# Gated cross-attention and expert layer on one core: both halves of the attention weights turned before they are weighted, twelve narrow heads on ScalarE, x normalised by GpSimd

## The chip, the core and the metric

The kernel runs on one core of a Trainium2 chip. The metric is the device time of one execution in microseconds (us), as the median of several runs; lower is better. The engines are TensorE (PE, with its weight loads as PEld), VectorE (DVE), ScalarE (ACT), GpSimd (POOL) and SyncE (SP), which here only issues transfers. Each runs its own instructions in order and waits for the others through semaphores.

## The reference

Per batch (64 of them, 128 tokens of width 128, 77 context rows, 16 heads of width 8):

```python
q = split_heads(layernorm(x) @ wq + bq); k = split_heads(ctx @ wk + bk); v = split_heads(ctx @ wv + bv)
logits = einsum('bhqd,bhkd->bhqk', q, k) / sqrt(dh) + (1.0 - mask) * -1e9
attn = softmax(logits, axis=-1) * group_prob[:, None, :, :]
out = einsum('bhqk,bhkd->bhqd', attn, v)          # heads joined again
x = x + tanh(g_xattn) * (out @ wo + bo)
# expert part, 32 experts of size 64, the 4 best of each token
gates = sigmoid(layernorm(x) @ expert_sel.T), kept for the top 4
x = x + tanh(g_ffn) * einsum('nef,efv->nv', relu(einsum('nd,edf->nef', xt, keys)) * gate_full, values)
```

## The kernel before

The program has two parts. The attention part works batch by batch. A function `step(t, ...)` exists for each engine and does at step t what that engine owes to several batches at once: the query and key projections of batch t+1, the logits and exponentials of batch t, the turned weights of batch t-1, the product with the values of batch t-2, the output projection of batch t-3. The order on each engine is the order in which `step` is written. The steps run from -3 to 66; some are written out, others are in loops of four. The expert part follows from about 368 us; it is not touched.

The 16 heads are four quads of four, each quad with its own PSUM bank for the logits (`bank_lg[r]`, 4 x 77 columns). A step goes like this:

- TensorE, `logits()`: four products of `kblk` with `qT` (line 379) and two mask products (lines 386, 391) write the four banks. They wait for `exp_done[0]` and `shifted` of the batch before, since its exponentials and additions read the same banks.
- VectorE: the maxima of quads 0 and 1 (line 959) and of 2 and 3 (line 976), negated. ScalarE: quads 0 and 1 go narrow, one exponential of 77 columns for each head with the maximum as bias and the sum taken along (line 673; the trace shows an ACTIVATE and the read of the accumulator for each). Then `exp_done[0]` is counted up. Quads 2 and 3 go wide: VectorE adds the maximum (line 995, twice 308 columns, into `soft`, then `shifted`), ScalarE takes one exponential of 616 columns (line 718, `exp_done[1]`), and VectorE sums them (line 951).
- The softmax weights need the factor `fside` (group_prob) and must be turned by TensorE for the product with the values. Of the 77 context rows, 64 are the main ones and 13 the rest. The second half of the heads (main rows) is turned unweighted (`turn_d`, line 425, into `bank_d`), and VectorE multiplies it by the turned factor `probT` on its way out of PSUM (line 983). The first half is weighted by GpSimd (`wmain`, line 1273), turned (`turn_p`, line 435, into `bank_p`) and copied out by ScalarE (line 680). The 13 rest rows of both halves are weighted by GpSimd (`wrem`, line 1280, twice).
- The reciprocal sums are spread to 128 columns by ScalarE (`rexp`, line 712) and turned; ScalarE copies the turned rest rows out (line 700, 256 columns) and the turned x and `rexp` in another copy (`ct`, line 704, 256 columns).
- x is normalised by ScalarE with scale and offset of each token (`xn`, line 686), three batches ahead.
- The values are projected by two products of 256 columns (line 412), since their weights are padded with zeros to strips of 32 columns for a head; VectorE adds the bias (line 1002).
- GpSimd also makes `vrem` (1289), `kblk` (1294), the mask (1298), `xb` (1302), the split of the expert weights (1312 to 1316), and in some steps the roots of the variances (`normal_part`).

SyncE reloads mask, `prob_g`, context and `probT` for later batches (`reload`), in this order, each after the batch that frees its slot.

The lines in which the wait for the logits is made:

```python
pe.wait_ge(q_ready, t + 1)
pe.wait_ge(kblk_ready, t + 1)
after(pe, exp_done[0], t)
after(pe, shifted, t)
```

## Time and profile before

| what | value |
|---|---|
| median of 3 runs | 726.12 us (725.09 to 726.22) |
| the profiled execution | 726.28 us, span 724.5 us |
| PE busy | 695.5 us (96%) |
| DVE busy | 601.3 us (83%) |
| POOL busy | 589.5 us (81%) |
| ACT busy | 537.7 us (74%) |
| granted TensorE clock, mean | 0.995 |

The shares are means over both parts. The rows further down give start, length in us, engine, line and operation, tile written <- tiles read, with partitions x elements and type. Instructions of one engine overlap, so their cost in a chain is the distance from one start to the next, not the length. "Idle" in square brackets is the time in which the engine stood before the instruction, with what released it.

### The profile page before, as it was taken

The numbers are of one execution on the slowest core, as the hardware profiler recorded it, in microseconds if no ns is written. First come the engines' busy times: TensorE is split into PE (matmuls) and PEld (weight loads), VectorE is DVE, ScalarE is ACT, GpSimd is POOL, SyncE is SP. The second block draws the span as 40 slices with busy tenths as digits, with TensorE's granted clock in tenths as the row PEclk, the third lists the DMA queues.
The fourth block names the chain that finished last, engine by engine and source line by source line (L and its number), as shares of the span: only waits on it lengthen the run. The fifth ranks groups of instructions, "written<-read, shape, count | busy, mean of one in ns | idle before, by whom it ended". The sixth has DMA issues, their size and how long they took to land.

```text
span 724.5 us, 21832 instructions
## 1 busy us (share of the span) xinstructions
PE 695.5 (96%) x5988; PEld 427.4 (59%) x5988; DVE 601.3 (83%) x1547; ACT 537.7 (74%) x1923; POOL 589.5 (81%) x881
## 2 busy tenths in 40 slices
PE   5898999999899999999999999999999999999997
PEld 4666777777677776677654444444444444444443
DVE  7899999998899999999978989776667776677753
ACT  5698999999899998999946555555555555655543
POOL 2668988889988989978868887887887887888885
PEclk9899999999999999999999999999999999999999
DMA  9422222222222222236408887998888988888983
GB/s 348 158 61 56 68 68 71 61 73 58 59 69 66 66 69 59 61 101 180 131 1 185 189 201 196 224 225 198 196 194 205 228 212 191 201 199 201 235 201 91
DMA packets 69703, 102.44 MB, mean 141 GB/s; under 512 B 16896, under 2 KB 52096, under 8 KB 69120
## 3 DMA queue, kind: packets, MB, share of 16 engines
q1 hardware_dynamic: 68624, 96.99, 54.3%
q10 hardware_dynamic: 1008, 4.59, 1.6%
q8 instruction: 34, 0.56, 0.3%
q14 instruction: 37, 0.30, 0.1%
HBM read 96.31 MB, written 5.24 MB: 140 GB/s over the span
## 4 chain that ended last, share of the span: by engine, by line
PE 57%; ACT 20%; DVE 10%; issue 6%; POOL 3%; DMA 2%; ACTq 1%; POOLq 0%; DVEq 0%; SPq 0%
ACT soft L673 12%; PE ps L572 8%; PE ps L573 7%; PE ps L574 7%; PE ps L588 7%; PE ps L590 7%; PE ps L589 7%; ACT xn L686 2%; PE ps L456 2%; DMA mask_in<-in_mask 2%; PE ps L379 2%; PE ps L435 1%; DVE negmax L976 1%; ACT qT L694 1%; ACT wT L680 1%
## 5 line engine op out<-in xcount | busy, mean ns | idle before, releaser
L1324 POOL TENSOR_TENSOR hid_lo<-hid,hid_hi 128x512 f16<-128x512 f32 x256 | 292.8, 1159 | 59.8 <-ACT hid_hi L772 48.1
L772 ACT CAST hid_hi<-hid 128x512 f16<-128x512 f32 x256 | 156.6, 617 | 152.2 <-DVE hid L1117 152.0
L1117 DVE SCALAR_TENSOR_TENSOR hid<-ps,gates_wide 128x512 f32<-128x512 f32 x256 | 176.1, 689 | 90.3 <-PE ps L574 65.6
L673 ACT ACTIVATE soft<-ps,negmax 128x77 f32<-128x77 f32 x512 | 169.4, 406 | 14.3 <-DVE negmax L959 13.8
L673 ACT ACTIVATION_READ_ACCUMULATOR soft<-ps,negmax 128x1 f32 x512 | 140.3, 286 | 0.0
L1273 POOL TENSOR_TENSOR wmain<-soft,prob_g 128x512 f32<-128x512 f32 x64 | 75.9, 1187 | 41.5 <-ACT soft L673 41.2
L572 PE MATMUL ps<-x_hi,keys_hi 128*128 128x512 f16 x256 | 97.2, 380 | 0.9 <-DVE x_all L971 0.9
L588 PE MATMUL ps<-hid_hi,values_hi 128*128 128x512 f16 x256 | 97.1, 379 | 0.2 <-POOL hid_lo L1324 0.2
L590 PE MATMUL ps<-hid_lo,values_hi 128*128 128x512 f16 x256 | 97.2, 380 | 0.0
L589 PE MATMUL ps<-hid_hi,values_lo 128*128 128x512 f16 x256 | 97.2, 380 | 0.0
L573 PE MATMUL ps<-x_lo,keys_hi 128*128 128x512 f16 x256 | 97.1, 379 | 0.0
L574 PE MATMUL ps<-x_hi,keys_lo 128*128 128x512 f16 x256 | 97.1, 379 | 0.0
L959 DVE TENSOR_REDUCE negmax<-ps 128x4 f32<-128x308 f32 x128 | 55.1, 473 | 9.4 <-PE ps L391 8.6
L1294 POOL TENSOR_TENSOR kblk<-kT,w 128x308 f32<-128x308 f32 x64 | 45.1, 704 | 21.6 <-DMA mask_in<-in_mask 11.2
L995 DVE TENSOR_TENSOR soft<-ps,negmax 128x308 f32<-128x308 f32 x128 | 54.7, 470 | 0.0
L379 PE MATMUL ps<-kblk,qT 32*128 32x308 f32 x512 | 51.9, 474 | 2.6 <-ACT soft L673 1.7
L976 DVE TENSOR_REDUCE negmax<-ps 128x4 f32<-128x308 f32 x128 | 54.4, 467 | 0.0
L951 DVE TENSOR_REDUCE sums<-soft 128x8 f32<-128x616 f32 x64 | 50.4, 788 | 4.2 <-ACT soft L718 1.6
L718 ACT ACTIVATE soft<-soft 128x616 f32<-128x616 f32 x64 | 49.0, 766 | 0.1
L1280 POOL TENSOR_TENSOR wrem<-soft,prob_g 128x104 f32<-128x104 f32 x128 | 48.2, 397 | 0.0
L435 PE MATMUL ps<-w,wmain 128*128 128x128 f32 x256 | 42.1, 288 | 2.5 <-DVE x_all L971 1.6
L680 ACT COPY wT<-ps 128x512 f32<-128x512 f32 x64 | 39.6, 618 | 6.3 <-PE ps L435 4.9
(188 smaller groups left out, 1523.2 us busy)
## 6 DMA issues: line engine op xcount, KB each, us to landing
gates_wide<-gates_dram SPq DMA_DIRECT2D x256, 256.0 KB, 7.3
mask_in<-in_mask SPq DMA_DIRECT2D x64, 128.0 KB, 2.1
ctxT<-in_ctx SPq DMA_DIRECT2D x64, 102.5 KB, 2.0
probT<-in_fsideT SPq DMA_DIRECT2D x64, 64.0 KB, 2.0
out<-keys_raw SPq DMA_DIRECT2D x16, 256.0 KB, 7.8
prob_g<-in_fside SPq DMA_DIRECT2D x64, 38.5 KB, 1.8
x_all<-in_x SPq DMA_DIRECT2D x1, 1280.0 KB, 16.1
keys_raw<-in_keys ACTq DMA_DIRECT2D x1, 1024.0 KB, 11.0
```

The costliest lines, as they stand in the source:

```text
L379: pe.matmul(ps[:, bank_lg[r], 0:4 * KEYS], qT[rows, p, :], kblk[rows, p].rearrange("p a b -> p (a b)"), start=True, stop=False)
L572: pe.matmul(o, keys_hi[:, w], x2_hi[:, p, :], start=True, stop=False)
L573: pe.matmul(o, keys_hi[:, w], x2_lo[:, p, :], start=False, stop=False)
L574: pe.matmul(o, keys_lo[:, w], x2_hi[:, p, :], start=False, stop=True).then_inc(u_done, 1)
L588: pe.matmul(o, values_hi[:, w], hid_hi[:, s, :], start=(f == 0), stop=False)
L589: pe.matmul(o, values_lo[:, w], hid_hi[:, s, :], start=False, stop=False)
L590: pe.matmul(o, values_hi[:, w], hid_lo[:, s, :], start=False, stop=(f == BLOCKS - 1)).then_inc(down_done, 1)
L673: v = act.activation(soft[:, p, h * KEYS:(h + 1) * KEYS], ps[:, bank_lg[r], (h - 4 * r) * KEYS:(h - 4 * r + 1) * KEYS], ACT.Exp, bias=negm ...
L772: act.copy(hid_hi[:, f % RING, :], hid[:, f % LAG, :]).then_inc(hhi_ready, 1)
L1117: dve.scalar_tensor_tensor(hid[:, f % LAG, :], ps[:, bank_u[f % UP], :], 0.0, gates_wide[:, f, :], ALU.max, ALU.mult).then_inc(hid_ready, 1)
L1273: pool.tensor_tensor(wmain[:].rearrange("p c (e k) -> p c e k", e=2), pairs(0)[:, :, KREM:KREM + P].rearrange("p c (e k) -> p c e k", e=2) ...
L1324: pool.tensor_tensor(hid_lo[:, f % RING, :], hid[:, f % LAG, :], hid_hi[:, f % RING, :], ALU.subtract).then_inc(hlo_ready, 1)
```

## The change

Five things change, all in the attention part.

1. Three quads go narrow on ScalarE (twelve heads), one goes wide. `exp_done[0]` is counted up after the twelfth head. VectorE adds and sums one quad (`SUMMED` = 12). `max_ready` has a semaphore for each quad.
2. The first half of the weights is turned unweighted too. VectorE multiplies it by `probT` out of PSUM, first thing in the step after. The `wmain` product on GpSimd and the copy on ScalarE fall away; `probT` and its semaphores have four slots.
3. GpSimd normalises x with two operations, four batches ahead, and spreads the reciprocal sums (`rexp`). It weights the rest rows of all heads at once.
4. The turned rest rows, x and `rexp` are copied out of PSUM by one copy of 512 columns into `wT`.
5. The values are projected without padding (two products of 64 columns), and VectorE puts them with two additions into the strips of `vmain`, which is zeroed once.

With them, the roots of group 4 are made in twelve steps of two operations (`normal_slice`) instead of four, and the steps from 28 to 63 are all written out.

```diff
@@ sizes
+SUMMED = 12
+VCOLS = HALF * DH
+W1_COLS = 3 * VCOLS + 5 * P
...
@@ SyncE
-                load_gT(k + 2, p)
+                load_gT(k + 2, (slot + 2) % RING4)
@@ TensorE
-                    pe.matmul(o[:, 0:P], wq_sb[:], ct[:, up, 0:P], start=True, stop=True)
+                    pe.matmul(o[:, 0:P], wq_sb[:], xnT[:, up, :], start=True, stop=True)
...
-                        last = pe.matmul(ps[rows, bank_v, 0:HALF * STRIP], ctxT[:, slot, KREM:KREM + KMAIN], wv_st[:, e, :], start=True, stop=True)
+                        last = pe.matmul(ps[rows, bank_v, 0:VCOLS], ctxT[:, slot, KREM:KREM + KMAIN], wv_main[:, e, :], start=True, stop=True)
...
-                    pe.wait_ge(w_ready, u + 1)
+                    pe.wait_ge(exp_done[0], u + 1)
...
-                        last = pe.transpose(ps[:, bank_p, c * P:(c + 1) * P],
-                                            wmain[:, c, :], ident[:])
+                        first = PAIR * c + KREM
+                        last = pe.transpose(ps[:, bank_p, c * P:(c + 1) * P], soft[:, up, first:first + P], ident[:])
@@ ScalarE
-                if batch(t - 2):
-                    act.wait_ge(p_done, t - 1)
-                    after(act, pv_done, t - 3)
-                    act.copy(wT[:, p, 0:4, :].rearrange("p c k -> p (c k)"), ps[:, bank_p, :]).then_inc(p_copied, 1)
-                if batch(t + 3):
+                if isinstance(t, int) and t <= 0:
...
-                if batch(t - 2):
-                    after(act, oT_ready, t - 3)
-                    act.copy(wT[:, p, 8:10, :].rearrange("p c k -> p (c k)"), ps[:, bank_c, 0:2 * P])
                 if batch(t + 2) or batch(t - 2):
+                    if batch(t - 2):
+                        after(act, oT_ready, t - 3)
                     after(act, qk_done, min(t + 1, B) if isinstance(t, int) else t + 1)
-                    cols = slice(0 if batch(t + 2) else P, 2 * P if batch(t - 2) else P)
-                    act.copy(ct[:, p, cols], ps[:, bank_c, 2 * P + cols.start:2 * P + cols.stop]).then_inc(ct_copied, 1)
+                    cols = slice(0 if batch(t - 2) else 2, 4 if batch(t - 2) else 3)
+                    act.copy(wT[:, p, 8 + cols.start:8 + cols.stop, :].rearrange("p c k -> p (c k)"),
+                             ps[:, bank_c, cols.start * P:cols.stop * P]).then_inc(ct_copied, 1)
                 if batch(t):
                     after(act, rsum_ready, t - 1)
                     after(act, w_ready, t - 1)
+                    after(act, p_done, t - 1)
+                    after(act, d_done, t - 1)
                     exponentials(0)
-                if batch(t - 1):
-                    act.wait_ge(rsum_ready, t)
-                    after(act, ct_done, t + 3)
-                    act.copy(rexp[:], rsum[:, q, :, None].broadcast_to([P, H, DH])).then_inc(rexp_ready, 1)
                 first_group(t)
                 if batch(t):
-                    exponentials(1).then_inc(exp_done[0], 1)
+                    exponentials(1)
+                    exponentials(2).then_inc(exp_done[0], 1)
                     act.wait_ge(shifted, t + 1)
-                    o = soft[:, p, HALF * KEYS:H * KEYS]
+                    o = soft[:, p, SUMMED * KEYS:H * KEYS]
                     act.activation(o, o, ACT.Exp).then_inc(exp_done[1], 1)
@@ VectorE
+                if batch(t - 2):
+                    dve.wait_ge(p_done, t - 1)
+                    after(dve, pv_done, t - 3)
+                    dve.tensor_tensor(wT[:, p, 0:4, :], ps[:, bank_p, :].rearrange("p (c k) -> p c k", c=4),
+                                      probT[:, (slot - 2) % RING4, None, :].broadcast_to([P, 4, P]), ALU.mult).then_inc(p_copied, 1)
...
-                    for r in range(2, 4):
-                        v = dve.tensor_tensor(heads_of(soft[:, p, 4 * r * KEYS:4 * (r + 1) * KEYS]),
-                                              heads_of(ps[:, bank_lg[r], 0:4 * KEYS]),
-                                              negmax[:, p, 4 * r:4 * r + 4, None].broadcast_to([P, 4, KEYS]), ALU.add)
+                    v = dve.tensor_tensor(heads_of(soft[:, p, SUMMED * KEYS:H * KEYS]), heads_of(ps[:, bank_lg[3], 0:4 * KEYS]),
+                                          negmax[:, p, SUMMED:H, None].broadcast_to([P, 4, KEYS]), ALU.add)
                     v.then_inc(shifted, 1)
...
-                    dve.tensor_tensor(vmain[:, q, :], ps[:, bank_v, 0:HALF * STRIP], bv_st[:], ALU.add).then_inc(vmain_ready, 1)
+                    for e in range(2):
+                        rows = slice(KMAIN * e, KMAIN * e + KMAIN)
+                        v = dve.tensor_tensor(free_dims(vmain[rows, q, DH * e:DH * e + 1], (2 * STRIP, HALF // 2), (STRIP + 2 * DH, 2), (1, DH)),
+                                              spots(ps[rows, bank_v, 0:VCOLS]), spots(bv_main[rows, :]), ALU.add)
+                    v.then_inc(vmain_ready, 1)
@@ GpSimd
-                    pool.wait_ge(exp_done[0], t)
+                    pool.wait_ge(exp_done[1], t)
                     pool.wait_ge(g_ld[q], used(-1) * 16)
...
+                    pool.tensor_tensor(wrem[:, 0:H * KREM].rearrange("p (c e k) -> p c e k", e=2, k=KREM),
+                                       free_dims(soft[:, q, :], (PAIR, HALF), (KREM + P, 2), (1, KREM)),
+                                       prob_g[:, q, None, None, KMAIN:KEYS].broadcast_to([P, HALF, 2, KREM]), ALU.mult).then_inc(w_ready, 1)
...
+                    pool.tensor_tensor(rexp[:], rsum[:, q, :, None].broadcast_to([P, H, DH]), ones[:].rearrange("p (h d) -> p h d", d=DH),
+                                       ALU.mult).then_inc(rexp_ready, 1)
...
+                    pool.wait_ge(xn_ready, t + 4)
+                    pool.wait_ge(ct_done, t + 3)
+                    pool.tensor_tensor(xn[:, p, :], x_all[:, b, :].rearrange("p o d -> p (o d)"),
+                                       rstd1[:, b].broadcast_to([P, D]), ALU.mult).then_inc(xs_ready, 1)
+                    pool.wait_ge(xs_ready, t + 1)
+                    pool.tensor_tensor(xn[:, p, :], xn[:, p, :], offset1[:, b].broadcast_to([P, D]), ALU.add).then_inc(xn_ready, 1)
```

The step of ScalarE in the steps before the loop, before the change (names in brackets are the semaphores it waits for; `soft` are the weights, `wT` the turned ones, `ct` the turned x and `rexp`):

```order
L680 COPY wT<-ps 128x512 [waits pv_done,p_done]
L686 ACTIVATE xn<-x_all,offset_all,rstd_all 128x128 [waits ct_done]
L691 ACTIVATE kT<-ps,w 128x90 [waits kblk_ready,qk_done]
L694 ACTIVATE qT<-ps,bias_qs 128x128 [waits lg_done3]
L700 COPY wT<-ps 128x256 [waits oT_ready,ct_done]
L704 COPY ct<-ps 128x256 [waits qk_done]
L673 ACTIVATE soft,sums<-ps,negmax 128x77 [waits max_ready0,w_ready,rsum_ready]
L673 ACTIVATE soft,sums<-ps,negmax 128x77 x3
L712 COPY rexp<-rsum 128x128 [waits ct_done,rsum_ready]
L673 ACTIVATE soft,sums<-ps,negmax 128x77 [waits max_ready1]
L673 ACTIVATE soft,sums<-ps,negmax 128x77 x3
L718 ACTIVATE soft<-soft 128x616 [waits shifted]
```

and with the change:

```order
L689 ACTIVATE kT<-ps,w 128x90 [waits kblk_ready,qk_done]
L692 ACTIVATE qT<-ps,bias_qs 128x128 [waits lg_done3]
L701 COPY wT<-ps 128x512 [waits qk_done,oT_ready,ct_done]
L675 ACTIVATE soft,sums<-ps,negmax 128x77 [waits d_done,p_done,max_ready0,w_ready,rsum_ready]
L675 ACTIVATE soft,sums<-ps,negmax 128x77 x3
L675 ACTIVATE soft,sums<-ps,negmax 128x77 [waits max_ready1]
L675 ACTIVATE soft,sums<-ps,negmax 128x77 x3
L675 ACTIVATE soft,sums<-ps,negmax 128x77 [waits max_ready2]
L675 ACTIVATE soft,sums<-ps,negmax 128x77 x3
L715 ACTIVATE soft<-soft 128x308 [waits shifted]
```

Three of the six short operations between the wide exponential and the first narrow one are gone, one more quad stands ahead of the wide exponential, and this is now 308 wide.

The step of GpSimd before the change:

```order
L1273 TENSOR_TENSOR wmain<-soft,prob_g 128x512 [waits p_done,g_ld0,exp_done0]
L213 REGISTER_ALU
L1280 TENSOR_TENSOR wrem<-soft,prob_g 128x104 [waits ct_done]
L1280 TENSOR_TENSOR wrem<-soft,prob_g 128x104 [waits exp_done1]
L1289 TENSOR_TENSOR vrem<-vrem_m,bv_rem 128x128 [waits pv_done,vremm_ready]
L1291 ISA
L1294 TENSOR_TENSOR kblk<-kT,w 128x308 [waits lg_done3,k_copied,mask_ld0]
L1298 TENSOR_SCALAR mask<-mask_in 128x256
L1302 ISA [waits x1_ready]
L1302 TENSOR_TENSOR xb<-x_all,bo_g 128x128
```

and with the change:

```order
L1275 TENSOR_TENSOR wrem<-soft,prob_g 128x208 [waits ct_done,g_ld1,exp_done1]
L1283 TENSOR_TENSOR vrem<-vrem_m,bv_rem 128x128 [waits pv_done,vremm_ready]
L1288 TENSOR_TENSOR kblk<-kT,w 128x308 [waits lg_done3,k_copied,mask_ld1]
L1292 TENSOR_SCALAR mask<-mask_in 128x256
L1297 TENSOR_TENSOR rexp<-rsum,ones 128x128 [waits ct_done,rsum_ready]
L1301 ISA [waits x1_ready]
L1301 TENSOR_TENSOR xb<-x_all,bo_g 128x128
L1311 REGISTER_ALU
L1313 ISA [waits ct_done,xn_ready]
L1313 TENSOR_TENSOR xn<-x_all,rstd_all 128x128
L1316 REGISTER_ALU [waits xs_ready]
L1316 TENSOR_TENSOR xn<-xn,offset_all 128x128
```

`wmain` is gone, all of the step now starts behind `exp_done1`, and `rexp` and the two `xn` operations stand behind `kblk` and the mask.

## Rows read from the trace of the kernel before

**Rows 1.** Busy time of each engine in two stretches, with granted clock and DMA.
```profile
50.00:100.00 50.00, 46.27 (x573) 34.49 (x570) 48.56 (x148) 46.73 (x216) 42.79 (x98) 1.00 0.24 64
200.00:250.00 50.00, 50.00 (x629) 37.72 (x618) 46.76 (x126) 50.00 (x233) 43.27 (x87) 1.00 0.26 69
```

**Rows 2.** Timeline of ScalarE over one step (start, length, engine, line, out<-in).
```profile
206.25 0.79 ACT L718 ACTIVATE soft<-soft 128x616 f32<-128x616 f32 x1
206.87 0.64 ACT L680 COPY wT<-ps 128x512 f32<-128x512 f32 x1
207.34 0.57 ACT L686 ACTIVATE xn<-x_all,offset_all,rstd_all 128x128 f32 x1
207.74 0.40 ACT L691 ACTIVATE kT<-ps,w 128x90 f32<-128x90 f32 x1
...
208.72 0.44 ACT L673 ACTIVATE soft<-ps,negmax 128x77 f32<-128x77 f32 x1
...
209.93 0.42 ACT L712 COPY rexp<-rsum 128x128 f32<-128x128 f32 x1
...
211.40 0.79 ACT L718 ACTIVATE soft<-soft 128x616 f32<-128x616 f32 x1
```

**Rows 3.** Timelines of steps 53 and 31, around the logits (square brackets: idle time, releaser).
```profile
303.69 0.24 ACT L673 ACTIVATION_READ_ACCUMULATOR soft<-ps,negmax 128x1 f32 x1
...
304.18 0.80 PE L379 MATMUL ps<-kblk,qT 32*128 32x308 f32 x8 [0.34 <-ACT soft L673]
...
184.92 0.80 PE L379 MATMUL ps<-kblk,qT 32*128 32x308 f32 x8
...
185.68 0.62 PE L391 MATMUL ps<-eyes,mask 128*128 128x256 f16 x4
...
186.00 0.86 DVE L959 TENSOR_REDUCE negmax<-ps 128x4 f32<-128x308 f32 x2 [0.80 <-PE ps L391]
...
186.60 0.33 ACT L673 ACTIVATE soft<-ps,negmax 128x77 f32<-128x77 f32 x1 [0.43 <-DVE negmax L959]
```

**Rows 4.** Timeline of VectorE in step 7, from maximum to maximum.
```profile
59.37 0.85 DVE L959 TENSOR_REDUCE negmax<-ps 128x4 f32<-128x308 f32 x2
...
61.21 0.68 DVE L983 TENSOR_TENSOR wT<-ps,probT 128x512 f32<-128x512 f32 x1
61.81 0.85 DVE L995 TENSOR_TENSOR soft<-ps,negmax 128x308 f32<-128x308 f32 x2
62.58 0.41 DVE L1002 TENSOR_TENSOR vmain<-ps,w 128x256 f32<-128x256 f32 x1
...
63.52 0.79 DVE L951 TENSOR_REDUCE sums<-soft 128x8 f32<-128x616 f32 x1
64.23 0.47 DVE L959 TENSOR_REDUCE negmax<-ps 128x4 f32<-128x308 f32 x1
```

**Rows 5.** Groups of GpSimd from 200 to 250 us (busy, mean ns, idle before).
```profile
L1273 POOL TENSOR_TENSOR wmain<-soft,prob_g 128x512 f32<-128x512 f32 x10 | 11.8, 1184 | 6.5 <-ACT soft L673 6.5
L1280 POOL TENSOR_TENSOR wrem<-soft,prob_g 128x104 f32<-128x104 f32 x20 | 7.4, 393 | 0.0
...
L1313 POOL TENSOR_TENSOR scaled<-values_raw,scale_w 128x128 f32<-128x128 f32 x3 | 1.2, 395 | 0.0
```

**Rows 6.** Timeline of ScalarE: line 718 in steps 8, 29, 32, 43, 56 and 63.
```profile
67.77 0.79 ACT L718 ACTIVATE soft<-soft 128x616 f32<-128x616 f32 x1
...
176.93 0.79 ACT L718 ACTIVATE soft<-soft 128x616 f32<-128x616 f32 x1
...
195.95 0.79 ACT L718 ACTIVATE soft<-soft 128x616 f32<-128x616 f32 x1
...
252.60 0.79 ACT L718 ACTIVATE soft<-soft 128x616 f32<-128x616 f32 x1
...
325.23 0.79 ACT L718 ACTIVATE soft<-soft 128x616 f32<-128x616 f32 x1
...
360.66 0.72 ACT L718 ACTIVATE soft<-soft 128x616 f32<-128x616 f32 x1
```

154 lines of the change are left out of this document (96 added, 58 removed).

## Prediction, made before the changed kernel ran

> **What bounds the kernel now.** The span falls into an attention part, 64 batches in 67 overlapping steps until about 368 us, and an expert part after it, which the change leaves alone. The attention part is where every edit lies, so I read it in this order: the busy time by stretch, one whole step of ScalarE, a step in which TensorE had to wait for ScalarE, a step of VectorE that ran without a gap, GpSimd's groups, and the same exponential from step to step.
>
> In an undisturbed stretch of 50 us TensorE and ScalarE show no idle time, VectorE 93% and GpSimd 87% [rows 1]. All four are nearly full, and the step repeats every 5.15 us: the wide exponential of line 718 starts at 206.25 and again at 211.40 [rows 2]. Start to start, ScalarE's step is: the wide exponential 0.62, the copy of line 680 0.47, the normalisation of line 686 0.40, the two projections' copies and the two 256-wide copies 0.98, four heads of line 673 1.21, and the copy of line 712 with four more heads 1.47. That is the whole 5.15. With heads at 1.21 for four, 0.26 is left for line 712 and for a short wait before the wide exponential.
>
> Behind this lies a loop that the reader must see, because it is what I think decides. TensorE's logits of a batch go into the four banks that the exponentials of the previous batch read. So they wait for `exp_done[0]` (line 375). The loop is: last narrow exponential of a batch, logits of the next batch, VectorE's first maximum, first narrow exponential of the next batch. Now it runs over eight heads, and ScalarE's wide exponential and its six copies fill the time in which the logits and maxima come.
>
> The trace has each piece in a step where the receiving engine did wait. TensorE stood 0.34 us for line 673, and its logits began at 304.18, 0.49 after the last accumulator read began at 303.69 [rows 3]. From the first logit matmul (184.92) to the mask matmul of line 391 it is 0.76, from there to the maximum of line 959, for which VectorE had waited, 0.32, and from the maximum to the first exponential, for which ScalarE had waited, 0.60 [rows 3]. Together 0.49 + 1.68 = 2.17 us from the last read of one batch to the first exponential of the next.
>
> **The change, part by part.**
>
> *ScalarE.* It loses line 680 (0.47), line 686 (0.40) and the 0.26 of line 712 with its wait. It gains four narrow heads (1.21). The wide exponential shrinks from 616 to 308 elements: its price lies between one narrow head (0.30, a quarter of 1.21) and 0.62 [rows 2], and I take 0.40, near the middle since 308 is halfway. The two copies of 256 become one of 512; line 680 has that size at 0.47, so I cost this at nothing. Work per step: 5.15 - 0.47 - 0.40 - 0.26 - 0.22 + 1.21 = 5.01. By work alone ScalarE would gain 0.14 a step.
>
> *The loop.* `exp_done[0]` now comes after twelve heads. From the first exponential to the beginning of the last accumulator read it is 3 x 1.21 less the 0.09 between such a read and what follows it, so 3.54. The loop closes after 3.54 + 2.17 = **5.71 us**. With eight heads (2 x 1.21 - 0.09 = 2.33) and at most 0.26 for line 712 it is now no more than 4.76. Today it has 0.39 or more to spare under 5.15; then it is the longest thing in the step. ScalarE will stand idle for 5.71 - 5.01 = 0.70 before the first exponential. Nothing queued behind the logits on TensorE is late through it, since all of TensorE moves with it. For the bounds: the read is 0.24 long there, and if it is 0.1 longer after twelve heads in a row, the signal comes that much later; if the 0.49 holds some of TensorE's own time (the stall proper was 0.34), 0.1 may go. So 5.60 to 5.82, and I take 5.71, the rows' own sum.
>
> *VectorE.* A gapless step took 59.37 to 64.23, 4.86 us [rows 4]. It gains the multiplication of the other half, which by line 983 is 0.60. The sum over four heads instead of eight saves half of line 951's 0.71, and one of the two additions of line 995 saves half of 0.77. The values' addition of line 1002 (256 elements, 0.41 long) becomes two of 64 elements on half the rows: between nothing and 0.41 each, so -0.4 to +0.4, and I take 0, since a quarter of the elements in two pieces lies between. New step: 4.86 + 0.60 - 0.36 - 0.38 = 4.72, and 0.2 more where two statistics run. It hides under 5.71. If the loop did not bind, VectorE would still fit under ScalarE's 5.01.
>
> *GpSimd.* 43.27 us in 50 [rows 1] are 4.46 a step. Out go `wmain` (1.18) and two `wrem` (0.39 each) [rows 5]. In come one `wrem` of 208 elements, between 0.39 (104 elements) and 1.18 (512), by a line through both 0.60; `rexp`, of 128 elements, and two operations on `xn` of 128 each. Line 1313 is such a product with a broadcast column at 0.40 [rows 5]. The second `xn` waits for the first through a semaphore, for which I add 0.1. Sum: 4.46 - 1.96 + 0.60 + 3 x 0.40 + 0.1 = 4.40. Hidden under 5.71, with 1.3 to spare. `rexp` is made behind `kblk` and the mask in GpSimd's order, and TensorE needs it only as the last turn of its step, so its later place costs nothing in an undisturbed step.
>
> *The root of the variances* (group 4) is spread over twelve steps. Before, it held the steps up: from 176.93 to 195.95 three steps took 19.02, which is 3.57 over 3 x 5.15 [rows 6]. With two small operations a step GpSimd stays at about 5.2, so the stalls go.
>
> *The rest.* TensorE's two value matmuls shrink from 256 to 64 columns, its turns keep their number, and it idles then, so I cost this at 0. The first weights are fewer bytes, which can only bring the start forward; 0. `probT` gets four slots, since its batch is now read one step later; its load is still issued two batches ahead.
>
> **The sum.** From step 8 to the last, line 718 goes from 67.77 to 360.66: 55 steps in 292.89 us [rows 6]. Changed: 55 x 5.71 = 314.1. In the stretch from 252.60 to 325.23, 13 steps now take 72.63, 5.68 over 13 x 5.15, because VectorE works on the expert gates and ScalarE on three more copies [rows 6]. VectorE's 1.0 of slack will take in most of its share, but the three copies lie inside the twelve heads, in the loop. I leave 2.2 of the 5.68 (bounds 0 and 5.7). So 316.3, or +23.4. Steps 0 to 7 hold VectorE's statistics and wait for loads; where VectorE sets the pace they win its 0.14, where nothing else holds them they rise to 5.71, and `rexp` now stands behind `kblk`, which waits there for its mask: +1.5, between -1 and 8 x 0.56 = +4.5. The tail after the last batch: 0, within 1 either way. The profiled execution took 726.28, which is 0.16 above the median of the runs. 726.28 + 23.4 + 1.5 = **751.2**, so 751.
>
> **The rivals.**
>
> *ScalarE's work stays the limit (faster).* If the logits came early enough, the step would be 5.01. That takes off 55 x 0.14 = 7.7, the 3.6 of the roots and about 3 of the gates: 712. For it speaks that ScalarE shows no idle time now and loses work. It needs 2.17 to be 1.61 or less to be even with today's step, and all steps in which an engine waited say otherwise. 0.06.
>
> *The loop binds, but shorter.* If a part of the 2.17 overlaps (the signal comes before the read's end, the banks' maxima are picked up earlier), the step is 5.3 to 5.5 and the time 729 to 740. 0.06.
>
> *GpSimd becomes the limit.* Its new operations have no row of their own. They would have to cost 1.3 more than 4.40, for instance 0.8 for each `xn` and `rexp`, to reach 5.71; each 0.1 beyond adds 5.5 us. At 6.0 a step it is 767. 0.05.
>
> *TensorE's clock falls.* TensorE will now stand for about a fifth of each step. Between 50 and 100 us it was busy 46.27 of 50, with several late steps, and its granted clock stayed at 1.00, the 2.4 GHz level [rows 1]. At the lower level, 1.2 GHz, the 0.76 of the logits and what follows up to the maximum would double: at least 0.8 a step more, 795 us. 0.03. The Trainium skill, "TensorE: Matmul & The Clock Gate", section "HAM oscillation — how this bites in real kernels", says that an array which pauses again and again between bursts can swing between the two levels; by that rule this rival is the case, and rows 1 speak against it only for smaller pauses than these.
>
> **How the numbers follow.** The forecast has 0.80. Its own bounds are 55 x 0.11 = 6 for the loop, 3 for the start and 2 to 3 for the gates, which do not all fall on one side: 743 to 759. I give 742 to 760, which leaves out the faster rival, the clock, and most of the other two, under 2 in 10 together. About 0.2% (1.5 us) is what a measurement of this kernel can tell from no change. Faster by more than that only by the first rival: 0.06. The same only where the loop is just as long as today's step: 0.02. Slower: 0.92.
>
> **What would show it.** Right: line 718's successor (line 715) every 5.7 us in the undisturbed steps; ScalarE idle by about 0.7 before the first exponential of each batch, released by VectorE's maximum; TensorE waiting for ScalarE's line 675 before the logits; granted clock 1.00; VectorE and GpSimd with about a microsecond of idle time a step; steps 30 to 32 no longer than the others. Wrong: a step of 5.0 to 5.2 with ScalarE full (first rival), GpSimd without a gap, or a clock below 1.00. The weakest steps are the 0.49 from read to logits and the +1.5 of the start.

## The result and the profile after

The changed kernel took **754.07 us**, the median of its runs (750.6 to 754.53), beside 726.17 us for the kernel before on the same chip. The ratio is 1.038, with a 95% interval of 1.034 to 1.041: **slower**, as forecast (751.0, range 742 to 760). The profiled run took 753.81 us, of which the span is 752.0.

I read the profile in the order of the prediction. First the busy time by stretch, which answers to [rows 1]. The columns are the stretch, its length, the busy time of TensorE, its weight loads, VectorE, ScalarE and GpSimd (with instructions), the granted clock and DMA.

```profile
50.00:100.00 50.00, 41.09 (x515) 33.58 (x514) 44.79 (x143) 40.99 (x227) 37.52 (x96) 0.93 0.22 57
200.00:250.00 50.00, 41.74 (x563) 34.30 (x561) 42.79 (x125) 44.41 (x248) 40.94 (x101) 1.00 0.23 60
```

Between 200 and 250 us TensorE and ScalarE showed no idle time before; now every engine stands for at least 5.5 us of 50, at the same clock. A stretch that becomes slower while all its engines become emptier is held by waits, not by the work of one engine. ScalarE's timeline of one step shows its part of it (it answers to [rows 2]):

```profile
204.13 0.27 ACT L675 ACTIVATION_READ_ACCUMULATOR soft<-ps,negmax 128x1 f32 x1
204.23 0.52 ACT L715 ACTIVATE soft<-soft 128x308 f32<-128x308 f32 x1
204.58 0.40 ACT L689 ACTIVATE kT<-ps,w 128x90 f32<-128x90 f32 x1
204.79 0.44 ACT L692 ACTIVATE qT<-ps,bias_qs 128x128 f32<-128x128 f32 x1
205.04 0.66 ACT L701 COPY wT<-ps 128x512 f32<-128x512 f32 x1
206.33 0.33 ACT L675 ACTIVATE soft<-ps,negmax 128x77 f32<-128x77 f32 x1 [0.62 <-DVE negmax L956]
...
209.86 0.26 ACT L675 ACTIVATION_READ_ACCUMULATOR soft<-ps,negmax 128x1 f32 x1
209.95 0.52 ACT L715 ACTIVATE soft<-soft 128x308 f32<-128x308 f32 x1
```

TensorE's and VectorE's timelines between the read at 204.13 and the head at 206.33 answer to [rows 3]:

```profile
204.65 0.80 PE L379 MATMUL ps<-kblk,qT 32*128 32x308 f32 x8 [0.97 <-ACT soft L675]
...
205.42 0.62 PE L391 MATMUL ps<-eyes,mask 128*128 128x256 f16 x4
```

```profile
205.74 0.86 DVE L956 TENSOR_REDUCE negmax<-ps 128x4 f32<-128x308 f32 x2 [0.48 <-PE ps L391]
```

Three engines wait once a step, each for the next one around the loop: TensorE's logits for ScalarE's twelfth head, VectorE's maximum for the mask product, ScalarE's first head for that maximum. The pieces are 0.52 from the read to the logits, 0.77, 0.32, 0.59, and 3.53 from the first head to the twelfth's read (206.33 to 209.86). That is 5.73 with rounding, and the wide exponential repeats after 5.72. Pieces that follow each other from a read to the next one must add up to the step; what makes them a loop is that each receiver waited, and what bears the prediction out is that they have the sizes that it took from other steps. The chain of waits for 204 to 210 us, by line, holds the same lines and nothing of GpSimd:

```profile
by line: ACT soft L675 68.2%; PE ps L379 13.0%; DVE negmax L956 8.2%; issue 7.3%; PE ps L391 3.9%; PE ps L386 0.8%; ACTq L673 0.6%; ACTq L215 0.6%
```

The wide exponential from step to step answers to [rows 6]. Steps 2, 3, 6, 7, 8 and the last:

```profile
33.06 0.52 ACT L715 ACTIVATE soft<-soft 128x308 f32<-128x308 f32 x1
39.83 0.52 ACT L715 ACTIVATE soft<-soft 128x308 f32<-128x308 f32 x1
...
57.00 0.52 ACT L715 ACTIVATE soft<-soft 128x308 f32<-128x308 f32 x1
65.21 0.53 ACT L715 ACTIVATE soft<-soft 128x308 f32<-128x308 f32 x1
72.49 0.52 ACT L715 ACTIVATE soft<-soft 128x308 f32<-128x308 f32 x1
...
388.58 0.52 ACT L715 ACTIVATE soft<-soft 128x308 f32<-128x308 f32 x1
```

This splits the whole difference. Up to step 8 it is 72.49 against 67.77, so +4.72. Over the 55 steps it is 316.09 against 292.89, so +23.20. From there to the end of the span it is 363.42 against 363.84, so -0.42. The sum, 27.50, is the difference of the spans (752.0 and 724.5). Of the 4.72, 1.73 is there at the first wide exponential already (18.05 against 16.32). Little of this can be the change's: in the profiles of the twelve kernels below that exponential came at 15.88 to 17.85, at 16.9 on average in the seven built on the changed version and at 16.6 in the five built on the one before. The other 3.0 us arose in steps 0 to 8.

**Steps 0 to 8** have two places that [rows 4] did not warn of. In step 1 GpSimd waits for a load before `kblk`, and `rexp` stands behind both; TensorE's turn of it waits too:

```profile
24.36 0.70 POOL L1288 TENSOR_TENSOR kblk<-kT,w 128x308 f32<-128x308 f32 x1 [5.10 <-DMA mask_in<-in_mask]
25.03 0.41 POOL L1292 TENSOR_SCALAR mask<-mask_in 128x256 f16<-128x256 int32 x1
25.40 0.41 POOL L1297 TENSOR_TENSOR rexp<-rsum,ones 128x128 f32<-128x128 f32 x1
```

```profile
25.86 0.42 PE L496 MATMUL ps<-w,rexp 128*128 128x128 f32 x1 [2.35 <-POOL rexp L1297]
...
60.86 0.76 PE L474 MATMUL ps<-wo_g,oT 128*128 128x128 f32 x2 [2.05 <-DVE wT L944]
```

The second line is step 7. TensorE waits there for the first half's multiplication, which VectorE makes at 60.04, behind statistics and the scales of the expert part (56.71 to 60.04 with hardly a gap). What follows is slower: the four turns of line 425 took 1.06 at 61.42, and take 0.60 elsewhere. After the wait in step 1 it is the same: the logits at 27.02 took 1.41, and take 0.80 elsewhere. The busy time by stretch gives the reason; the granted clock is its third number from the end:

```profile
22.00:26.00 4.00, 1.66 (x13) 1.19 (x13) 3.96 (x8) 2.95 (x19) 1.64 (x4) 0.93 0.48 143
26.00:30.00 4.00, 4.00 (x27) 2.88 (x26) 2.03 (x6) 1.63 (x7) 3.50 (x11) 0.58 0.03 6
...
57.00:61.00 4.00, 1.52 (x17) 0.96 (x18) 3.86 (x14) 1.49 (x6) 2.05 (x4) 0.89 0.17 42
61.00:67.00 6.00, 6.00 (x48) 5.21 (x48) 4.98 (x16) 4.14 (x25) 3.92 (x14) 0.51 0.19 53
```

In step 7 TensorE was busy for 1.52 of 4 us, and then its granted clock stood at 0.51, the 1.2 GHz level, for 6 us; the kernel before was busy for 2.55 of the same 4 us and shows 1.00 in both stretches. In step 1 it was busy for 1.66 of 4 us, and the next 4 us had 0.58; the kernel before was busy for 3.42 there and had 1.00 in the next 4.

### The profile page after: what moved, and what is told of

Read it like the earlier page. It is cut to its first block, busy times and chain, and to the rows that moved or that the text cites. A ratio compares the mean times of both kernels' runs of the same rounds, so it can differ in the third digit from the quotient of the medians.

```text
span 752.0 us, 22204 instructions
## 1 busy us (share of the span) xinstructions
PE 672.5 (89%) x5988; PEld 431.2 (57%) x5988; DVE 601.5 (80%) x1612; ACT 532.0 (71%) x2183; POOL 576.8 (77%) x937
## 4 chain that ended last, share of the span: by engine, by line
PE 54%; ACT 22%; DVE 14%; issue 7%; DMA 1%; ACTq 0%; DVEq 0%; POOL 0%; POOLq 0%
ACT soft L675 22%; PE ps L574 7%; PE ps L576 7%; PE ps L575 7%; PE ps L590 7%; PE ps L591 7%; PE ps L592 7%; PE ps L379 6%; DVE negmax L956 4%; DVE negmax L973 2%; PE ps L391 2%; DVE wT L980 1%; PE ps L600 1%; DVE bn_all L826 1%; PE ps L532 1%
## 5 line engine op out<-in xcount | busy, mean ns | idle before, releaser
L675 ACT ACTIVATE soft<-ps,negmax 128x77 f32<-128x77 f32 x768 | 237.0, 348 | 47.1 <-DVE negmax L956 47.1
L675 ACT ACTIVATION_READ_ACCUMULATOR soft<-ps,negmax 128x1 f32 x768 | 175.9, 229 | 0.0
L379 PE MATMUL ps<-kblk,qT 32*128 32x308 f32 x512 | 52.5, 476 | 58.2 <-ACT soft L675 58.2
L1275 POOL TENSOR_TENSOR wrem<-soft,prob_g 128x208 f32<-128x208 f32 x64 | 38.8, 607 | 75.5 <-ACT soft L715 75.0
L379 PEld LDWEIGHTS ps<-kblk,qT 32*128 32x128 f32 x512 | 22.2, 186 | 66.6 <-issue 66.4
L701 ACT COPY wT<-ps 128x512 f32<-128x512 f32 (+1 forms) x68 | 43.4, 638 | 4.2 <-PE ps L496 4.1
L980 DVE TENSOR_TENSOR wT<-ps,probT 128x512 f32<-128x512 f32 x64 | 43.6, 681 | 0.0
L944 DVE TENSOR_TENSOR wT<-ps,probT 128x512 f32<-128x512 f32 x64 | 43.4, 678 | 0.0
L436 PE MATMUL ps<-w,soft 128*128 128x128 f32 x256 | 42.3, 288 | 1.1 <-DVE x_lo L985 1.1
L590 PEld LDWEIGHTS ps<-hid_hi,values_hi 128*128 128x128 f16 x256 | 25.0, 98 | 30.8 <-issue 0.7
```

The costliest lines, as they stand in the source:

```text
L379: pe.matmul(ps[:, bank_lg[r], 0:4 * KEYS], qT[rows, p, :], kblk[rows, p].rearrange("p a b -> p (a b)"), start=True, stop=False)
L590: pe.matmul(o, values_hi[:, w], hid_hi[:, s, :], start=(f == 0), stop=False)
L675: v = act.activation(soft[:, p, h * KEYS:(h + 1) * KEYS], ps[:, bank_lg[r], (h - 4 * r) * KEYS:(h - 4 * r + 1) * KEYS], ACT.Exp, bias=negm ...
```

## The experiments

Twelve kernels ran, each against fresh runs of the kernel before (725.5 to 726.43). "Step" is the distance of the wide exponentials in undisturbed steps; the steps from 8 to 28, in which VectorE also makes token statistics, stand apart where they differ.

| kernel | us | ratio, 95% interval | step 8 to 28 | later step |
|---|---|---|---|---|
| changed | 754.07 | 1.038 (1.034 to 1.041) | 5.72 | 5.72 |
| no accumulated sums | 713.41 | 0.982 (0.978 to 0.986) | 5.07 | 4.69 |
| logits in halves | 740.87 | 1.021 (1.019 to 1.023) | 5.52 | 5.52 |
| changed, eight narrow heads | 749.43 | 1.033 (1.031 to 1.035) | 5.78 | 5.39 |
| two operations doubled | 758.99 | 1.046 (1.043 to 1.049) | 5.72 | 5.72 |
| before, twelve narrow heads | 775.39 | 1.068 (1.066 to 1.069) | 6.12 | 6.12 |
| changed, both moved | 750.58 | 1.033 (1.032 to 1.034) | 5.72 | 5.72 |
| changed, `rexp` moved | 751.02 | 1.034 (1.032 to 1.035) | 5.72 | 5.72 |
| changed, multiplication moved | 752.66 | 1.037 (1.035 to 1.038) | 5.72 | 5.72 |
| before, roots sliced | 722.44 | 0.995 (0.993 to 0.996) | 5.16 | 5.16 |
| roots, values | 722.84 | 0.996 (0.995 to 0.997) | 5.18 | 5.15 |
| roots, values, `rexp` late | 724.80 | 0.998 (0.997 to 0.999) | 5.18 | 4.9 to 5.5 |
| roots, `rexp` early | 724.53 | 0.998 (0.997 to 0.999) | 5.02 and 5.20 in turn | 5.0 to 5.5 |

### Shortening the heads: no accumulated sums

```diff
-   ACT.Exp, bias=negmax[:, p, h:h + 1], accum_out=sums[:, p, h:h + 1])
+   ACT.Exp, bias=negmax[:, p, h:h + 1])
...
+            dve.memset(sums[:], 1.0)
```

> The changed kernel, with its twelve narrow exponentials a batch written without their accumulated sum; the sums of the first twelve heads are set to 1 once, so this run leaves out the normalisation of these heads (and nothing else). Theory (the loop logits, maxima, twelve narrow heads, logits binds): the heads leave out 192 accumulator reads of 0.23 us in every 16 steps, and a head costs what an activation of 77 elements costs when the next one follows it, 0.2 to 0.22. The loop becomes 12 x 0.21 + 2.1 = 4.6 us, so something else then sets the step: VectorE's 4.7 to 5.1 or GpSimd's 4.6. I expect the wide exponential of line 715 every 4.8 to 5.2 us and 715 to 730 us in all. Rival (another engine's work, VectorE or GpSimd, already sets the 5.72): the step stays within 0.1 of 5.72 and the time within 748 to 756.

713.41 us, and the step fell from 5.72 to 4.69: the rival falls. ScalarE and VectorE of one step:

```profile
205.12 2.70 ACT L675 ACTIVATE soft<-ps,negmax 128x77 f32<-128x77 f32 x12 [0.50 <-DVE negmax L957]
207.63 0.54 ACT L715 ACTIVATE soft<-soft 128x308 f32<-128x308 f32 x1
```

```profile
202.29 0.47 DVE L992 TENSOR_TENSOR soft<-ps,negmax 128x308 f32<-128x308 f32 x1
...
206.98 0.47 DVE L992 TENSOR_TENSOR soft<-ps,negmax 128x308 f32<-128x308 f32 x1
```

From first head to wide exponential it is 2.51 us (0.21 a head), where the changed kernel has 3.62 (0.30 a head). The loop then is 2.1 + 2.5 = 4.6. VectorE has no gap between the two additions at 202.29 and 206.98, so its own work is 4.69, and 5.07 with statistics. Both ends lie a little under what I expected: the later steps (4.69, not 4.8 to 5.2) and the time (713, not 715 to 730).

### Cutting the loop at the logits

TensorE computes quads 0 and 1 after the eighth head, and quads 2 and 3 after the twelfth:

```diff
-                    after(pe, exp_done[0], t)
-                    after(pe, shifted, t)
-                    for r in range(QUADS):
+                    for half in range(2):
+                        if half == 0:
+                            after(pe, exp_ab, t)
+                        else:
+                            after(pe, exp_done[0], t)
+                            after(pe, shifted, t)
+                        quads = range(2 * half, 2 * half + 2)
...
-                    exponentials(1)
+                    exponentials(1).then_inc(exp_ab, 1)
```

> The changed kernel, with TensorE's logits in two halves: quads 0 and 1 wait only for the first eight heads (a semaphore of its own, raised after them), quads 2 and 3 for the twelfth head and for VectorE's addition, as all four did. TensorE's matmuls are the same in another order. Theory (the loop through the logits binds): the first half of the logits, its masks and the first maxima now lie beside heads 8 to 11, so the loop is cut: two shorter ones remain, 8 heads plus 2.17 = 4.5, and twelve heads plus about 0.5 + 0.7 + 0.3 + 0.6 for quads 2 and 3, whose exponentials come only after those of quads 0 and 1, so that this one is hidden too. The step falls to ScalarE's 5.0 or to TensorE's or VectorE's work, 5.1 to 5.3 us: 720 to 733 us in all. Rival A (the twelve heads and not their place in the loop, that is ScalarE's plain work, set the step): 5.7 remains, 750 to 756. Rival B (TensorE waits in its order twice a step and what is queued behind comes late): 5.4 to 5.6, 735 to 748.

740.87 us, step 5.52: better by 13 us than the changed kernel, and not what I expected. The value is in rival B's region, but its cause, a wait within TensorE's order, is not there. TensorE's wait of 0.97 before the logits is gone, and its timeline has no gap:

```profile
203.32 0.79 PE L385 MATMUL ps<-kblk,qT 32*128 32x308 f32 x4
203.94 0.19 PE L393 MATMUL ps<-eyes,mask 26*128 26x52 f16 x2
204.07 0.40 PE L398 MATMUL ps<-eyes,mask 128*128 128x256 f16 x2
204.39 0.79 PE L385 MATMUL ps<-kblk,qT 32*128 32x308 f32 x4
```

Four matmuls on two strips of 32 rows take 0.79, and the changed kernel's eight on four strips take 0.80. Split in two, the same logits cost TensorE twice: 102.7 us busy in all against 52.5. From 200 to 250 us TensorE is busy 50.00 of 50. That alone would not show that it sets the step (in the experiment with the values, below, it did not), but the others now wait for it once a step:

```profile
204.39 0.86 DVE L963 TENSOR_REDUCE negmax<-ps 128x4 f32<-128x308 f32 x2 [0.21 <-PE ps L398]
```

```profile
204.98 0.33 ACT L682 ACTIVATE soft<-ps,negmax 128x77 f32<-128x77 f32 x1 [0.43 <-DVE negmax L963]
```

The chain of waits from 200 to 212 us holds TensorE's instructions alone. So 5.52 is now TensorE's work, and the loop through the twelfth head no longer sets the step. I had wrongly counted "the same matmuls" at the same time. The Trainium skill, "TensorE: Matmul & The Clock Gate", section "Part 3: Packing small matmuls — row/col tiling", says that matmuls on different strips of the array run at the same time; the trace agrees, with 0.80 for four strips and 0.79 for two.

### The change without its third narrow quad

```diff
-SUMMED = 12
+SUMMED = 8
...
-                    exponentials(1)
-                    exponentials(2).then_inc(exp_done[0], 1)
+                    exponentials(1).then_inc(exp_done[0], 1)
```

VectorE adds and ScalarE's wide exponential takes the third quad as well.

> The changed kernel with two narrow quads instead of three, as in the kernel before: the fourth quarter's and the third quarter's heads are shifted by VectorE and go through the wide exponential (616 elements), VectorE sums eight heads. Everything else of the change stays. Theory (the twelve heads in the loop make it longer): the loop is 2 x 1.21 - 0.09 + 2.17 = 4.5 us and does not bind; VectorE has 4.72 + 0.36 + 0.38 = 5.46 us of work a step by the prediction's sum, ScalarE 5.01 - 1.21 + 0.22 = 4.0. So VectorE sets a step of 5.2 to 5.5 us, with ScalarE idle for more than 1 us a step: 725 to 742 us. Rival (the moved multiplications, GpSimd's new work or the turned order are what costs, not the third quad): the step stays at 5.6 to 5.8, 746 us or more.

749.43 us. The late steps are right (5.39, between 5.2 and 5.5; the prediction's sum gave 5.46), but the time lies in the rival's region. Two things were too small in my sum: steps 8 to 28 take 5.78, where 5.46 and the 0.2 for statistics give 5.66, and steps 0 to 8 take 58.67 us instead of 54.44. What separates the theories is who waits. From 200 to 250 us:

```profile
200.00:250.00 50.00, 47.26 (x591) 36.33 (x593) 49.55 (x141) 39.40 (x187) 43.60 (x107) 1.00 0.24 65
```

VectorE is at 49.55, ScalarE at 39.40 of 50. So without the third quad VectorE binds, not the loop. The third quad is what the change needs to make room on VectorE for the second multiplication, and it is what makes the loop long. Either way the step is longer than before.

### Doubling the new work off the loop

The first half's multiplication and `rexp` are each made once more, into tiles that nobody reads.

> The changed kernel with two of its new operations done once more each, into tiles that nobody reads: VectorE's multiplication of the turned first half (512 elements, 0.68 us) and GpSimd's spreading of the reciprocals (0.41 us). Theory (neither engine sets the undisturbed step, the loop through the logits does): VectorE's step was 4.69 us where it set the pace (the run without accumulated sums), so it has 1.0 to spare under 5.72, and a start-to-start of 0.60 more still fits; GpSimd's 4.7 plus 0.41 too. The wide exponential stays at 5.72 in the undisturbed steps; in the 28 steps with the token statistics (0.38 more on VectorE) it becomes 5.72 to 5.8, and the starting steps, where VectorE is late, take 0 to 6 us more: 754 to 762. Rival (VectorE or GpSimd sets the step together with the loop): 0.4 to 0.6 more in each of 55 steps, 776 us or more.

The undisturbed steps kept 5.72, though VectorE was busy 49.59 of 50 us from 100 to 150 us and GpSimd 39.82 (45.26 and 35.98 in the changed kernel). Of the 758.99 us, 3.2 came before step 8 (75.72 instead of 72.49), and 1.6 in the 55 steps, nearly all where the expert gates are made. Neither engine sets the step.

### The third narrow quad alone

```diff
-                    exponentials(1).then_inc(exp_done[0], 1)
+                    exponentials(1)
+                    exponentials(2).then_inc(exp_done[0], 1)
...
-                    for r in range(2, 4):
+                    for r in range(3, 4):
```

> The kernel before with the third narrow quad as its only edit (its additions and its sums for the other half shrink to four heads with it). ScalarE has 1.21 more and 0.22 less work than its 5.15, so 6.14 us a step; the loop is 12 heads, the copy of the reciprocals between them and 2.17: 3.54 + 0.26 + 2.17 = 5.97. Theory (what the third quad does is put four more heads into ScalarE's step and into the loop, and the rest of the change only takes ScalarE's own work down to 5.01): wide exponential every 6.0 to 6.15, so 55 x 0.9 to 1.0 = 50 to 55 more than before less the stalls of the roots that it now covers: 768 to 781 us. Rival (the loop is there but the third quad is not what makes it long; the later turn of the first half and the new waits before the first exponential do): below 5.6 a step, under 752 us.

775.39 us, step 6.12, as expected. ScalarE is busy 50.00 of 50 there, VectorE 33.89. So by itself the third quad costs 49 us, here by ScalarE's own work. The operations that the change takes off ScalarE give back the way from 6.12 to 5.72. They cannot give more, since from there on the loop holds the step. That is where their gain went.

### The start: two operations moved

`rexp` goes ahead of `kblk` on GpSimd; VectorE's multiplication of the first half goes to the end of the same step. First both together, then each alone.

```diff
...
+                if batch(t - 1):
+                    dve.wait_ge(p_done, t)
+                    after(dve, pv_done, t - 2)
+                    dve.tensor_tensor(wT[:, q, 0:4, :], ps[:, bank_p, :].rearrange("p (c k) -> p c k", c=4),
+                                      probT[:, (slot - 1) % RING4, None, :].broadcast_to([P, 4, P]), ALU.mult).then_inc(p_copied, 1)
...
```

> The changed kernel with two operations moved in their engine's order, nothing else: VectorE multiplies the turned first half at the end of the same step instead of at the beginning of the next (behind its work on the statistics), and GpSimd spreads the reciprocals ahead of the mask product of the keys instead of behind it. Theory (the start's extra 2.5 us over the forecast come from these two places: TensorE waited 2.35 us for the spread reciprocals in step 1, and 2.05 us for the multiplied half in step 7, after which its clock was at the lower level): both waits go, the wide exponential of step 8 comes 2 to 5 us earlier than 72.49, the undisturbed steps keep their 5.72, and the time is 748 to 752. Rival (the start waits for loads and statistics anyway): step 8 within 0.8 us of 72.49 and 753 to 755.

> The changed kernel with only the spreading of the reciprocals moved in GpSimd's order, ahead of the keys' mask product. With both moves the wide exponential of step 8 came at 69.59 instead of 72.49. Theory (each of the two places costs its own wait): step 1 loses its wait, the wide exponential of step 3 comes about 2 us earlier than 39.83; TensorE's wait for VectorE's multiplication in step 7 and the lower clock after it stay, so step 8 is at 70 to 71.5 and the time 751.5 to 753.5. Rival (the two are one chain, and the second wait exists only because the first made the step late): step 8 at 69.6, 750.6 in all, clock 1.00 between 50 and 100 us.

> The changed kernel with only VectorE's multiplication of the turned first half moved, to the end of the same step. Theory: the wait of 2.35 us in step 1 stays, so step 3 is at 39.8; step 7 loses TensorE's wait for the multiplication and the clock stays at 1.00 between 50 and 100 us, so step 8 is 1 to 2.5 us earlier than 72.49, and the time 751.5 to 753.5. Rival (the clock falls in any case, with the waits of the start, and the multiplication's place does not matter): clock 0.93 there and step 8 within 0.5 of 72.49.

Start of the wide exponential in three steps, the granted clock in three stretches (us), and the time:

| | step 0 | step 3 | step 8 | clock 26 to 30 | 38 to 46 | 50 to 100 | us |
|---|---|---|---|---|---|---|---|
| changed | 18.05 | 39.83 | 72.49 | 0.58 | 1.00 | 0.93 | 754.07 |
| `rexp` moved | 17.09 | 38.36 | 70.65 | 1.00 | 1.00 | 0.93 | 751.02 |
| multiplication moved | 17.18 | 39.59 | 71.45 | 0.62 | 0.79 | 1.00 | 752.66 |
| both | 17.06 | 38.30 | 69.59 | 1.00 | 0.79 | 1.00 | 750.58 |

With `rexp` moved the fall after step 1 is gone; step 3 comes 1.5 us earlier, not the 2 expected, and 1.0 of that is there at step 0. With the multiplication moved the fall of step 7 is gone, but another one stands earlier, between 38 and 46 us, where the changed kernel has 1.00. So both rivals of the single edits are wrong on the clock between 50 and 100 us, but the second edit displaced a fall rather than removed it. Nor is the late multiplication needed for one: the kernel without accumulated sums has it and shows 1.00 from 50 to 100 us, and "roots, values, `rexp` late" below is without it and shows 0.57 from 63 to 71 us. Each of these clocks is from one profile.

From step 0 to step 8 the two edits win 0.9 and 0.2 us alone and 1.9 together (54.44 in the changed kernel, 51.45 in the one before). That is less than the waits themselves: with the multiplication moved, step 7 to 8 took 5.72 instead of 7.28, but step 4 to 5, in the stretch with the low clock, took 6.57 instead of 5.72. The medians fell by 3.0, 1.4 and 3.5 us; the runs of the changed kernel are spread over 3.9. So the two places together are worth 2 to 3.5 us, and how that divides between them stays open.

### Parts of the change that lengthen no loop

The kernel before with the sliced roots:

```diff
-                if MID * UNROLL <= t < (MID + 1) * UNROLL:
-                    normal_part(4, t - MID * UNROLL)
+                if MID * UNROLL <= t < LAST:
+                    normal_slice(4, t - MID * UNROLL)
```

> The kernel before with one edit: the root of the variances of group 4 is made by GpSimd in slices over twelve steps instead of in one unrolled stretch. Theory (three steps took 3.57 us more than 5.15 each for it, and GpSimd has 0.7 a step for the slices): steps 29 to 31 take 5.15 like the others, the rest stays: 722 to 723.5 us. Rival (the slices make GpSimd the limit of twelve steps, 0.1 to 0.4 in each): 723.5 to 727.

722.44 us, 3.6 less than the 726.07 beside it, with steps 29 to 31 at 5.16. It is the fastest of the complete kernels tried, 0.5% under the kernel before; the next one is not clearly different from it.

With the unpadded values added (`wv_main`, two additions of 64 as in the change):

> The kernel before with the sliced roots (722.44 us by itself) and the unpadded values: TensorE's two value matmuls of a pair have 64 columns instead of 256, VectorE's one addition of 256 elements becomes two of 64. Theory (TensorE's columns lie in the shadow of the other engines and VectorE's two additions at 0.22 cost what its one at 0.41 did): within 0.8 us of 722.44; with VectorE's addition 0.03 to 0.05 dearer, the 28 steps with statistics go to 5.18 and the time to 722.5 to 724. Rival (TensorE, which shows no idle time in the kernel before, sets the step together with ScalarE, so fewer columns are a gain): below 5.10 a step in the steps without statistics, 717 to 720 us.

722.84 us. TensorE went from 50.00 busy in 50 to 47.55 (200 to 250 us), and the step stayed at 5.15, with ScalarE still at 50.00. TensorE showed no idle time and yet did not set the step. In steps 8 to 28 the two additions made it 5.18 instead of 5.16.

That TensorE had time to spare in the kernel before can be seen between two of its groups. The first two lines are of the kernel before, the others of the changed one:

```profile
208.19 0.39 PE L474 MATMUL ps<-wo_g,oT 128*128 128x128 f32 x2
208.53 0.63 PE L425 MATMUL ps<-w,soft 128*128 128x128 f32 x4
```

```profile
205.87 0.39 PE L474 MATMUL ps<-wo_g,oT 128*128 128x128 f32 x2
206.09 0.60 PE L425 MATMUL ps<-w,soft 128*128 128x128 f32 x4
```

From start to start it is 0.34 and 0.22, and the profile marks no idle time in either.

With `rexp` on GpSimd as well, behind the mask as in the change:

> The kernel before (eight narrow heads, the halves weighted as before) with only those parts of the change that lengthen no loop: the values as two matmuls of 64 columns with VectorE's addition into zeroed tiles, the roots' part spread in slices over twelve steps, and the reciprocals spread by GpSimd instead of ScalarE. The loop is then 2.33 + 2.17 = 4.50, ScalarE's work 5.15 - 0.26 = 4.89, VectorE's 4.86 and 0.2 more with statistics, GpSimd's 4.46 + 0.41 = 4.87 and more with the slices. Theory (each part is worth what it takes from the engine that then ends last): a step of 4.9 to 5.05 us instead of 5.15, and no stall at steps 30 to 32: 55 x 0.15 = 8 and 3.6 less than before, 711 to 718 us. Rival A (GpSimd, now the fullest, sets 5.2 or more): 724 to 735. Rival B (the new wait of TensorE for GpSimd's spread reciprocals costs what it costs in the changed kernel's start, and more): 720 to 728.

And `rexp` on GpSimd ahead of `kblk`, with padded values:

> The kernel before with the sliced roots and with the reciprocals spread by GpSimd, ahead of the keys' mask product; the values stay padded, since VectorE's one addition of 0.41 is no longer than the two of 0.22, and VectorE is the fullest engine in the 28 steps with statistics. The version with unpadded values and the late place had 5.18 in those steps, 4.9 to 5.5 behind them, and 2.4 us lost in the start. Theory: 5.15 in the steps with statistics (VectorE), 4.9 to 5.2 behind them with GpSimd full, step 8 at 67.5 to 68.5: 718 to 722 us. Rival (GpSimd's order, now with more work ahead of the mask product, makes TensorE's logits late): steps of 5.2 to 5.4 and 724 us or more.

724.80 and 724.53 us. The second lies in its rival's range; the first lies in those of both its rivals. Relieving ScalarE alone wins nothing, and the two lose their 2 us against the sliced roots in different places.

With `rexp` late the 55 steps take 289.26 us, as good as the 288.95 of the sliced roots. The loss is ahead of step 8 (70.19 instead of 67.61), with the clock at 0.57 from 63 to 71 us, where the sliced roots have 1.00: this is nearer to rival B. With `rexp` early step 8 comes at 67.19, and steps 8 to 12 take 3.3 us more than with the sliced roots (those to 9 and 10 are 6.63 and 6.36 long). TensorE waits there for GpSimd's `vrem`, which stands behind `wmain` and `wrem` in GpSimd's order:

```profile
67.17 0.42 PE L454 MATMUL ps<-wT,vrem 128*32 128x128 f32 x8 [1.22 <-POOL vrem L1284]
...
73.53 0.42 PE L454 MATMUL ps<-wT,vrem 128*32 128x128 f32 x8 [1.28 <-POOL vrem L1284]
```

From step 12 to 28 VectorE's own work leaves little to win: without a gap its step is 5.03 with the padded values (109.31 to 114.34, `rexp` early) and 5.18 with the two additions. Behind them GpSimd is full (49.45 of 50 from 200 to 250 us with the early `rexp`), with steps of 5.0 to 5.5 in turn.

## Why the prediction came out

**The loop: right, by its own pieces.** 3.53, 0.77, 0.32 and 0.59 against 3.54, 0.76, 0.32 and 0.60. The piece called the weakest, from the read to the logits, is 0.52 instead of 0.49. 5.72 against 5.71, and 316.1 against 316.3 for the 55 steps. Two experiments that shorten the loop in different places lower the step, and one that loads the engines beside it does not.

**ScalarE: nearly.** Its work is 5.72 - 0.62 = 5.10, not 5.01. The wide exponential was cheaper than I took it (0.35 from start to start, not 0.40), but the copy of 512 columns is 0.66 long before the pause. Nothing hung on it.

**VectorE: near, by two errors that cancel.** 4.69 where it sets the pace, against 4.72. The second multiplication cost its 0.60 from start to start. But the gapless step of [rows 4] holds one statistics operation, 0.21 from start to start, that the late steps do not have; the first two lines are of that step, the last two of the changed kernel:

```profile
62.91 0.28 DVE L1004 TENSOR_TENSOR vrem_m<-ps,w 128x128 f32<-128x128 f32 x1
...
63.31 0.28 DVE L1016 BATCH_NORM_STATS2 bn_all<-x_all 128x6 f32<-128x128 f32 x1
```

```profile
208.57 0.45 DVE L1002 TENSOR_TENSOR vmain<-ps,w 64x64 f32<-64x64 f32 x2
209.05 0.29 DVE L1006 TENSOR_TENSOR vrem_m<-ps,w 128x128 f32<-128x128 f32 x1
```

The values' addition cost 0.33 (62.58 to 62.91) and the two that replace it cost 0.48, so 0.15 more, where I had taken no change (and the length of 0.41 for the old cost). 0.21 too much and 0.15 too little nearly cancel; that the sum is only 0.03 off is luck. In the steps with two statistics the prediction had 4.92, and it is 5.07. Under 5.72 this was hidden; without the third quad it is the 5.78 of steps 8 to 28.

**GpSimd: right.** `wrem` 0.61 against 0.60, `rexp` 0.41 and `xn` 0.40 each, the second 0.48 behind the first. 40.94 busy in 50 us is 4.7 a step with the slices of the root, under the 5.2 that I had allowed with them. It was never on the path of an undisturbed step.

**Roots and gates: right.** Steps 30 to 32 take 5.72 or 5.73. The gates and their copies left 316.09 - 55 x 5.72 = 1.5, where I kept 2.2; three steps (44 to 46) are 5.99 for their extra copy among the heads.

**The start: a term that was mis-sized.** +1.5 forecast, with an end at +4.5; it was +4.72, just past that end. 1.73 of it came ahead of step 0 and is spread between single runs, which the bounds had no term for. The prediction named `rexp` behind `kblk` and gave it no price of its own, and it did not see that the multiplication's new place lies behind VectorE's scales in step 7. It had no term for a lower clock, which came after both waits. With both operations moved, steps 0 to 8 take 1.1 us more than before, which fits the 1.5 that the other causes were given. The tail was -0.4, within its 1 either way.

**The clock: right in the loop, wrong in the start.** TensorE idles 0.97 in every 5.72, and its clock is 1.00 from 100 us on. So the rival does not show in the loop. The Trainium skill, "TensorE: Matmul & The Clock Gate", section "HAM oscillation — how this bites in real kernels", tells of a kernel whose clock falls again and again in the pauses between its bursts; the pauses of that example are several times as long as this loop's 0.97, so the prediction was wrong to say that by it this rival is the case. In the start the clock did fall, to 0.58 over the 4 us after step 1's wait and to 0.51 for 6 us in step 7. The one run at 750.6 had a mean granted clock of 0.994, the profiled one 0.987; whether step 7 makes that difference was not looked at.

Rival 1 (ScalarE's work) would have been 712, rival 2 a step of 5.3 to 5.5, rival 3 a full GpSimd. The step of 5.72, the idle time of all engines and the doubled operations exclude all three.

## What to carry to other kernels

When all engines look full, look for the loop that they hide: add its pieces from steps in which each receiver really waited, and compare the sum with the step. Work that is put into such a loop costs its full length as soon as the loop is longer than the fullest engine; work taken off an engine is worth only the distance to whatever ends next. Try the parts of a bundle alone before calling it good or bad: of those tried here, only the sliced root was worth having.

## What the runs showed of the hardware

- An activation of 77 elements with its accumulated sum repeats after 0.30 us, without it after 0.21. Twelve heads differ by 1.1 us.
- Logits on two strips of 32 rows take as long (0.79) as on four (0.80).
- VectorE's two additions of 64x64 cost 0.48 from start to start, one of 128x256 cost 0.33: a quarter of the elements on half the rows, in two pieces, was dearer.
- TensorE at 50.00 busy in 50 us did not bind; with 47.55 the step was the same. Its busy time covers small gaps (0.12 between lines 474 and 425 in the kernel before, not marked as idle), so a full TensorE in the profile can still have time to spare.
- TensorE's granted clock stayed at 1.00 with 0.97 idle in every 5.72 us of the changed kernel; after its waits of 2.35 and 2.05 us in steps 1 and 7 it was 0.58 over 4 us and 0.51 over 6 us.
